# A graph layer's item table: eight numbers in eight words, or in four

### What does this kernel compute?

```python
def _gin_agg(h, src, dst, eps, n_nodes):
    agg = jax.ops.segment_sum(h[src], dst, num_segments=n_nodes)
    return (1.0 + eps) * h + agg
...
h = _gin_agg(x, src, dst, eps1, n)
h = relu(h @ W1a + b1a); h = relu(h @ W1b + b1b)
h = _gin_agg(h, src, dst, eps2, n)
out = relu(h @ W2a + b2a) @ W2b + b2b
...
x = x + gnn(layernorm(x), edges)
x = x + ffn(layernorm(x))          # gates, top 2 of 8 experts, gelu
```

### What does the change do?

Table rows are made in `table_n` as before, eight words for a group. VectorE then shifts every second word left by 12 bits and joins it with its neighbour, so that `table` holds four words for a group. TensorE loads the four words with one load instead of two loads of four, and takes each word apart with a bitwise and and a shift.

```diff
+WORDS = 4
+PACK = 12
...
-        table = at(o, "table", [P, IGROUPS, IG + 1], I32)
+        table = at(o, "table", [P, IGROUPS, WORDS], I32)
+        table_n = at(o + IGROUPS * WORDS * 4, "table_n", [P, IGROUPS, 2 * WORDS], I32)
...
+            word = [pe.alloc_register(f"word{k}") for k in range(WORDS)]
             reg = [pe.alloc_register(f"item{k}") for k in range(IG + 1)]
...
-                    for k in range(0, IG + 1, 4):
-                        pe.load(reg[k:k + 4], table[0:1, ds(n * TB + h, 1), k:k + 4].rearrange("p g k -> p (g k)"))
+                    pe.load(word, table[0:1, ds(n * TB + h, 1), :].rearrange("p g k -> p (g k)"))
+                    for k in range(WORDS):
+                        pe.reg_alu(reg[2 * k], word[k], 2 ** PACK - 1, ALU.bitwise_and)
+                        pe.reg_alu(reg[2 * k + 1], word[k], PACK, ALU.logical_shift_right)
                     pe.reg_alu(turn, reg[IG], 1, ALU.max)
...
-            v.tensor_scalar(table[one, :, IG:IG + 1], table[one, :, IG:IG + 1], 1, None, ALU.add).then_inc(tables_made, 1)
+            then(v.tensor_scalar(table_n[one, :, IG:IG + 1], table_n[one, :, IG:IG + 1], 1, None, ALU.add))
+            below, above = (table_n[one, :, :].rearrange("p g (w u) -> p g w u", u=2)[:, :, :, u] for u in range(2))
+            then(v.tensor_scalar(above, above, PACK, None, ALU.logical_shift_left))
+            v.tensor_tensor(table[one, :, :], below, above, ALU.bitwise_or).then_inc(tables_made, 1)
```

More of the change, by code:

```diff
@@ L65, in gnn_moe_kernel @@
     assert CB == 4 and CLAST == 32 and ITEMS < IPAD and IGROUPS % TB == 0 and IPAD <= 1024
-    assert ATILES % 8 == 0 and NB * 512 == 4096 and IG + 1 == 8 and (SW // DT) % 2 == 0
+    assert ATILES % 8 == 0 and NB * 512 == 4096 and IG + 1 == 2 * WORDS and NB * 512 <= 2 ** PACK and (SW // DT) % 2 == 0
     with ExitStack() as ctx:
@@ L172, in gnn_moe_kernel @@
         o = X2 + 20480
-        table = at(o, "table", [P, IGROUPS, IG + 1], I32)
-        o += IPAD // IG * (IG + 1) * 4
+        table = at(o, "table", [P, IGROUPS, WORDS], I32)
+        table_n = at(o + IGROUPS * WORDS * 4, "table_n", [P, IGROUPS, 2 * WORDS], I32)
+        o += IGROUPS * 3 * WORDS * 4
         ends = at(o, "ends", [P, ATILES // 2], I32)
@@ L934, in _ @@
             then(v.tensor_copy(row_i[one, :], row_t[one, :]))
-            v.tensor_scalar(table[one, :, 0:IG], row_i[one, :].rearrange("p (g k) -> p g k", k=IG), NB - 1, 9,
+            v.tensor_scalar(table_n[one, :, 0:IG], row_i[one, :].rearrange("p (g k) -> p g k", k=IG), NB - 1, 9,
                             ALU.bitwise_and, ALU.logical_shift_left)
             last_t = row_i[one, :].rearrange("p (g k) -> p g k", k=IG)[:, :, IG - 1:IG]
-            then(v.tensor_scalar(table[one, :, IG:IG + 1], last_t, 1, None, ALU.arith_shift_right))
-            v.tensor_scalar(table[one, :, IG:IG + 1], table[one, :, IG:IG + 1], 1, None, ALU.add).then_inc(tables_made, 1)
+            then(v.tensor_scalar(table_n[one, :, IG:IG + 1], last_t, 1, None, ALU.arith_shift_right))
+            then(v.tensor_scalar(table_n[one, :, IG:IG + 1], table_n[one, :, IG:IG + 1], 1, None, ALU.add))
+            below, above = (table_n[one, :, :].rearrange("p g (w u) -> p g w u", u=2)[:, :, :, u] for u in range(2))
+            then(v.tensor_scalar(above, above, PACK, None, ALU.logical_shift_left))
+            v.tensor_tensor(table[one, :, :], below, above, ALU.bitwise_or).then_inc(tables_made, 1)
             then(v.tensor_tensor(row_ends[one, :], psum[one, 3072 + IPAD:3072 + IPAD + ATILES], item_row[one, 0:ATILES], ALU.add))
```

### What did one profiled run look like?

How to read it: one execution, slowest core, us unless ns; L and a number is a source line. 1 busy time by engine, 2 the same in 40 slices (tenths; PEclk the granted TensorE clock), 3 DMA queues, 4 the chain that set the end, 5 groups by cost and what they waited for, 6 DMA issues and landing times.

```text
span 1302.8 us, 17794 instructions
## 1 busy us (share of the span) xinstructions
PE 1122.8 (86%) x5370; PEld 828.1 (64%) x5371; DVE 446.5 (34%) x1080; ACT 331.3 (25%) x619; POOL 305.3 (23%) x227
## 2 busy tenths in 40 slices
PE   2566666649999999999999999999999916999996
PEld 0223322337565565656587888888888815999995
DVE  7999988611010101010103122122212252333331
ACT  1677767601111111111110000000010102344432
POOL 1999940000000000000004020202022031444443
PEclk8788778869999999999999999999999957999999
DMA  7243344366242333512367243534442193344442
GB/s 217 101 189 151 164 201 201 158 236 221 95 147 81 121 110 100 203 67 89 130 274 260 97 154 120 171 97 154 137 128 95 47 327 78 60 76 67 69 69 31
DMA packets 76082, 178.94 MB, mean 137 GB/s; under 512 B 12450, under 2 KB 51307, under 8 KB 74373
## 3 DMA queue, kind: packets, MB, share of 16 engines
q1 hardware_dynamic: 63446, 159.72, 35.0%
q0 software_dynamic: 12144, 18.61, 7.0%
q10 hardware_dynamic: 447, 0.00, 0.0%
HBM read 114.37 MB, written 64.61 MB: 137 GB/s over the span
## 4 chain that ended last, share of the span: by engine, by line
PE 73%; DMA 8%; DVE 8%; issue 5%; ACT 3%; SPq 2%; DVEq 0%; POOL 0%; POOLq 0%; ACTq 0%
PE psum L713 34%; PE psum L732 7%; PE psum L695 6%; PE psum L742 6%; PE psum L850 6%; PE psum L861 5%; DMA out_dram<-yb,dest_i 4%; PE psum L779 3%; PE psum L724 3%; DVE pick_m L980 3%; DMA ring<-a_d 2%; DVE pick_s L980 2%; PE psum L716 1%; ACT strip L570 1%; SPq L397 1%
## 5 line engine op out<-in xcount | busy, mean ns | idle before, releaser
L713 PE MATMUL psum<-ring,gp 128*128 128x512 f32 (+1 forms) x1400 | 325.6, 384 | 3.9 <-ACT aT L579 2.0
L713 PEld LDWEIGHTS psum<-ring,gp 128*128 128x128 f32 x1400 | 247.8, 189 | 51.4 <-issue 2.8
L695 PE MATMUL psum<-pick_m,pick_s 128*128 128x400 f16 x616 | 147.9, 396 | 91.9 <-DVE pick_m L980 31.9
L713 PE MATMUL psum<-ring,xp 128*128 128x512 f32 (+1 forms) x700 | 174.5, 397 | 18.6 <-DVE diag_lo L1011 18.6
L695 PEld LDWEIGHTS psum<-pick_m,pick_s 128*128 128x128 f16 x616 | 67.7, 110 | 171.5 <-issue 150.4
L713 PEld LDWEIGHTS psum<-ring,xp 128*128 128x128 f32 x700 | 125.8, 190 | 52.8 <-issue 29.9
L980 DVE TENSOR_TENSOR pick_m<-key,col_h 128x2800 f16<-128x2800 f16 x88 | 151.9, 1727 | 0.0
L499 POOL DMA_INDIRECT rows_d<-rows,slot_i x50 | 49.4, 989 | 306.4 <-DVE slot_i L1107 292.9
L507 POOL DMA_INDIRECT out_dram<-yb,dest_i x54 | 86.2, 1596 | 141.6 <-DMA out_dram<-yb,dest_i 94.7
L478 POOL DMA_DIRECT2D g_d<-g_st x11 | 6.1, 559 | 468.1 <-DVE g_st L1020 468.0
L850 PEld LDWEIGHTS psum<-xbT,w_now 128*128 128x128 f32 x864 | 106.4, 194 | 4.9 <-ACT xbT L632 2.2
(11 more groups left out here) (176 smaller groups left out, 924.0 us busy)
## 6 DMA issues: line engine op xcount, KB each, us to landing
ring<-a_d SPq DMA_DIRECT2D x60, 1280.0 KB, 5.7
a_d<-strip SPq DMA_DIRECT2D x12, 3200.0 KB, 9.0
we<-in_L_ffn_W_dram SPq DMA_DIRECT2D x2, 4096.0 KB, 23.2
xb<-rows_d SPq DMA_DIRECT2D x54, 128.5 KB, 2.1
g_d<-g_st POOLq DMA_DIRECT2D x11, 512.0 KB, 3.0
ring<-a_d SPq DMA_DIRECT2D x10, 320.0 KB, 3.3
xp_f<-in_x_dram SPq DMA_DIRECT2D x1, 3072.0 KB
xs<-in_x_dram SPq DMA_DIRECT2D x1, 3072.0 KB
```

The costliest lines, as they stand in the source:

```text
L695: pe.matmul(psum[:, ds(off, MC)], pick_s[h][:, k, :], pick_m[h][:, k, :], start=False, stop=False, skip_group_check=True).then_inc(items_d ...
L713: mm = pe.matmul(to[:, 0:w], of, moving, start=(s == 0 and k == 0), stop=last and not mine)
```

### How fast was the old version?

| What | Value |
|---|---|
| time, median of three runs (lowest to highest) | 1303.99 us (1303.37 to 1304.19) |
| the profiled execution's own time | 1304.62 us |
| its span | 1302.8 us |
| TensorE matmul busy, of the span | 1122.8 us (86%) |
| VectorE / ScalarE / GpSimd busy | 446.5 / 331.3 / 305.3 us |
| item matmuls (line 695), first start to last start | 36.7 to 261.3 us, 616 of them |
| granted TensorE clock, 200 to 250 us and 300 to 420 us | 0.80 and 1.00 of full speed |

### What was predicted before the run?

The prediction took TensorE's instruction stream to bound the strip-building stage: about 0.2 us a group saved, 18 us in 88 groups, less 6 us for more frequent long gaps, about 12 us, giving 1292 us, range 1280 to 1312.

### Did it help?

About level: a run takes 0.34% more time than it did.

The kernel takes 1308.27 us with the change (median of nine runs, 1306.97 to 1313.10) against 1304.19 us before (median of nine, 1302.26 to 1305.20). The ratio is 1.0034, with a 95% interval of 1.0023 to 1.0045: slower by 3 to 6 us.

The account below looks back on a forecast made before the run.

Parts of the forecast that it names:

- TensorE's instruction stream bounds the stage: Stage building the adjacency strips: TensorE's instruction stream bounds it more than its array; savings or losses pass to the end whole.
- a load is worth 0.4 to 0.5 us: TensorE's stream, each group of seven: dropping one of two register loads saves 0.4 to 0.5 us of the 2.12 us.
- the way to the other side: TensorE's loads already overlap, so dropping one frees nothing; eight operations add 0.25 us a group, about 1320 us; slower 0.24.
- VectorE's masks leave at most some 20 us to win: Item stage: VectorE's pair of masks needs at least 2.07 us a group, a floor near 200 us.
- 0.03 us for a register operation: TensorE's stream: eight added operations cost 0.24 us a group; less 0.45 us saved, about 0.2 us a group won.
- The second term: TensorE's long gaps between groups: if they come by instruction count, they come about a fifth more often, 6 us lost.
- the sum: Item stage: 18 us won in 88 groups, 6 us lost to long gaps, leaving about 12 us won.
- the two added VectorE operations: VectorE's extra operations on the table: they lie in its wait for TensorE's sums and cost nothing.

### Why was the prediction wrong?

The forecast was 1292 us, about 12 us faster; the kernel took 1308.3 us, 4 us slower. The main cause of the slower time is the price of the register operations. TensorE's stream starts one every 0.097 us, so the eight that take four words apart hold it for about 0.75 us in every group of seven, where the load that they replace had held it for about 0.5 us. With eight such operations alone added to the kernel before, the stage grew by 62.8 us and the kernel from 1305.3 to 1364.4 us; with one load left out and no operations added, it fell to 1283.6 us. The change does both, and the first is larger. The two runs do not add up to the change's 4 us, because with the load alone gone TensorE's stream was no longer the limit: VectorE was, and the groups waited for 33 us in all. In the kernel with the change no group waits, and the load counts in full.

Point by point:

- That TensorE's instruction stream bounds the stage, and that what happens there passes to the end, was right. The stage grew by 5.2 us, the first matmul on the strips came 7.1 us later, and the median rose by 4.1 us. Of the 7.1 us, 0.5 are the later start of the stage and 1.4 lie between the last item and the strips read back, where the last store was issued 0.6 us later behind the last item and the first read 0.7 us later behind that store; the cause of these two is open.
- That a load is worth 0.4 to 0.5 us, and that two loads do not overlap, was right: with one load alone a free group took 1.62 us against 2.12 us. So the way to the other side that the prediction named, two overlapping loads, was not what happened, although the time did end on that side. The Trainium skill, in "DMA: Bandwidth & Descriptors", section "Latency and other measured facts", gives about 600 ns as the floor of a `tensor_load`, without saying from which memory. This case does not agree: four words from SBUF took 0.33 us with the DMA engines at a tenth of their time, and 0.92 us with a store under way.
- That VectorE's masks leave at most some 20 us to win was right: 21.7 us came when one load alone was taken out, and VectorE then set the pace.
- The step that failed is the term "0.03 us for a register operation", from which eight cost 0.24 us and the group was to gain about 0.2 us. An operation costs 0.097 us, so the group lost 0.21 to 0.24 us instead: 2.12 to 2.33 or 2.36 us. I had divided the 0.17 us between two matmuls by the work that I supposed between them. But the array set those 0.17 us: at half the granted clock seven matmuls took 2.51 us in place of 1.35. And the address arithmetic there is one fused operation for each matmul. The trace of before held a better row: the loop's own register operation, listed by source line, recorded as 32 ns at 44.2 us, with the branch behind it starting at 44.3 us.
- The second term, 6 us lost because the long gaps between groups (1.95 us where 0.77 us is usual) come by the count of instructions, had the wrong ground and the wrong sign. The long gaps are loads that a strip store lengthens from 0.33 to 0.92 us; with the stores moved behind the stage, none of the 176 loads in it was long. Half as many loads means fewer long ones, 25 in place of 45. What loads took beyond 0.332 us each fell from 28.3 us (86.7 less 176 x 0.332) to 16.2 us (45.4 less 88 x 0.332), 12.1 us won.
- So the sum should have read: 88 groups at 0.21 to 0.24 us, 18 to 21 us lost, less 12 us, or 6 to 9 us lost in the stage. The profile shows 5.2 us. Another 1.2 us of the difference is the clock of the very last group: before, it ran at 1.2 GHz (granted clock 0.50 from 259.4 to 261.8 us, behind a gap of 1.95 us) and took 2.51 us, after, at the full clock, 1.35 us. That leaves 5 to 8 us for the 5.2. VectorE's masks hide nothing in it: by the sequencer's records the groups waited 0.9 us in all before and not at all after.
- That the time still lies between the 1280 and 1312 us of the forecast is luck. Two errors of opposite sign cancelled in part: the operations cost 36 to 39 us more than the sum had them (18 us won there, 18 to 21 us lost here), and the long gaps came out 18 us better (6 us lost there, 12 us won here).
- That the two added VectorE operations, which join the table's words ahead of the stage, cost nothing was right. They took 0.33 and 0.51 us, and VectorE still waited 0.97 us for TensorE behind them, against 1.42 us. The first item matmul came 0.54 us later since the eight column matmuls that VectorE waits for there ran 2.56 us where they had run 2.08 us. That is not the change's doing: with the table left as it was, the runs with eight operations added and with the stores put behind the stage started at 37.4 and 38.1 us.

The two lines of the loop's own operation and branch, and the last group of the stage before and after:

```profile
L686 PEldq ALU_OP  x22: 32/32/32, 44.2 to 260.1; - x22
L686 PEldq COMPARE_BRANCH  x22: 76/208/227, 44.3 to 260.2; - x22
...
259.36 2.51 PE L695 MATMUL psum<-pick_m,pick_s 128*128 128x400 f16 x7 [1.95 <-issue]
...
266.27 1.35 PE L702 MATMUL psum<-pick_m,pick_s 128*128 128x400 f16 x7 [1.55 <-issue]
```

Between the two profiles 4.7 us of the 7.1 us came back, most of it at the change of layer near 650 us. The kernel before had waited 2.02 us there for ScalarE and then ran about 3.4 us at 1.2 GHz (granted clock 0.63 from 650.3 to 653.7 us and 0.81 to 656.0 us); the kernel after waited 0.52 us and its granted clock stayed at 1.00. No run tests it, but it looks like scatter and not like a gain: from the first matmul on the strips to the end, the six profiles of this study range from 1017.6 us (after) to 1022.2 us (before), with the other four between. The medians, 4.1 us apart, stand between the two readings.

### What carries over to other kernels?

Where an engine's own instruction stream bounds a loop, price every register operation by the start-to-start time of such operations in the trace, not by their recorded duration: here 0.092 to 0.097 us against 0.032 to 0.036 us. Packing numbers to save a load pays only while the operations that unpack them cost less than the load; here that is at most five operations for 0.5 us (an estimate from these figures), and the change needs eight. Before shortening such a stream, look at the engine next to it: VectorE's masks, at 2.06 us for a group and 2.46 us while GpSimd worked, capped the gain at about 22 us when a whole load was taken out.

### What did the runs show of the hardware?

- A register load of four words from SBUF took 0.33 us with the DMA engines at a tenth of their time, and 0.92 us while they stored a strip at 478 GB/s; with no store in the stage, no load in the stage was long.
- Two such loads, with one address operation between them, started about 0.50 us apart (median in the kernel before) and did not overlap.
- Register operations are recorded as 32 to 36 ns on TensorE's sequencer and start 92 to 97 ns apart; eight of them cost 0.75 to 0.79 us of the group's pace.
- Seven matmuls took 2.51 us at 1.2 GHz and 1.35 us at 2.4 GHz. With eight operations added, the groups still started 2.90 us and 2.91 us apart (medians); in the kernel before, with its shorter stream, 2.30 us and 2.12 us.
